# Setup of a four-layer graph network: order of the loads and of ScalarE's copies; a feed-forward half cut in chunks, with four message products behind the turns

### What is the reference?

```
h = relu(layernorm(x))                                   # setup: x, W1 and the edges are loaded
x = x + L0(h)            # L0: ((1+eps)h + sum over edges) @ W1.T, relu, @ W2.T, layernorm
h = relu(layernorm(x))
# L1: attention over edges, then
x1 = layernorm(h + a @ Wo) * ln1_g + ln1_b               # "l1a" in the kernel
f  = relu(x1 @ W1 + b1) @ W2 + b2                        # W1: 512x256, W2: 256x512
x  = x + layernorm(x1 + f) * ln2_g + ln2_b               # "l1b"
h = relu(layernorm(x))
# L2 begins with the messages (h @ Wm + bm) for every node, here times half of the next weight: 256 columns
x  = x + L2(h, edge_weight)
x  = x + L3(relu(layernorm(x)))
```

### What was edited?

The edge arrays are loaded ahead of x, and x's tile 2 alone (not tiles 2 to 4) shares a semaphore with the table K2; tiles 3 to 9 wait for the last group of loads. On ScalarE the copy of turned tile t - 2 is issued ahead of the mean of tile t, and a first Copy of one column comes before the loop. In the feed-forward half each chunk of the first product is evicted by itself, the second product's tiles 0 to 2 are issued ahead of chunk 1 and tile 3 ahead of chunk 2, the other six follow, and tile t's message is issued behind the turn of tile t + 1, where messages 4 to 9 alone wait for the last sum. The sums read PSUM banks in a new order.

```diff
@@ -271,11 +271,14 @@
             return GH * ((w + 1) % PS_N)
         def x_part(t):
-            return ("x_in0", 16) if t < 2 else ("x_in1", 32) if t < 5 else ("x_in", 9 * 16)
+            return ("x_in0", 16) if t < 2 else ("x_in1", 32) if t < 3 else ("x_in", 9 * 16)
         def m_at(t):
             return (4 * BANK + t * 256) if t < 4 else (t - 4) * 256
+
+        def l1b_bank(t):
+            return (0, 3, 0, 3, 1, 2, 0, 3, 1, 2)[t]
         def v_bank(t):
             return 4 + t % 2 if t < T - LATE_V else 5 + t % 2
...
@@ -308,14 +311,14 @@
             sp.dma_start(growI, A["dst_rows"]).then_inc(sem("rows_in"), 16)
             sp.dma_start(K1[:, :], A["k1"][:, 0:NK1]).then_inc(sem("rows_in"), 16)
-            load_x(0, 2, "x_in0")
-            sp.dma_start(ew, A["weight_cols"]).then_inc(sem("edges_in"), 16)
             sp.dma_start(dstI, A["dst_cols"]).then_inc(sem("edges_in"), 16)
             sp.dma_start(srcI, A["src_cols"]).then_inc(sem("edges_in"), 16)
+            sp.dma_start(ew, A["weight_cols"]).then_inc(sem("edges_in"), 16)
+            load_x(0, 2, "x_in0")
             sp.dma_start(wa4, A["L0_W1T"].rearrange("(k p) o -> p k o", p=P)).then_inc(sem("l0_w_in"), 16)
+            load_x(2, 3, "x_in1")
             sp.dma_start(K2, A["k2"]).then_inc(sem("x_in1"), 16)
-            load_x(2, 5, "x_in1")
-            load_x(5, T - 1, "x_in")
+            load_x(3, T - 1, "x_in")
             load_last_x()
             sp.dma_start(iota, A["iota"]).then_inc(sem("x_in"), 16)
             sp.dma_start(key_base, A["k1"][:, NK1:NK1 + 2 * NW]).then_inc(sem("x_in"), 16)
...
@@ -617,25 +620,55 @@
                     if after and t > lag:
                         after(t - lag - 1)
-            def by_chunks(st, parts, done, before=None):
-
-
-                def then(i):
-                    for j, (last, at_tile) in enumerate(((4, 4), (8, 8), (T, T - 1))):
-                        if i != at_tile:
-                            continue
-                        if j == 0:
-                            pe.wait_ge(sem(st + "_y"), T)
-                        if j == 1 and before:
-                            pe.wait_ge(sem(before), 2)
-                        pe.wait_ge(sem(st + "_ht"), last)
-                        s0, sn = CH[j]
-                        for (b0, w), name in zip(parts, done):
-                            for k in range(KF):
-                                i_ = mm(bank(b0 + j, sn), w(k), ht[:, k, s0:s0 + sn], start=k == 0, stop=k == KF - 1)
-                            if j == len(CH) - 1:
-                                i_.then_inc(sem(name), 1)
-                return then
+            def l1b_tile(t):
+
+                n = rows(t)
+                if t == 0:
+                    pe.wait_ge(sem("bias_parts"), BIAS_STEPS)
+                pe.wait_ge(sem("l1_f1_ev"), 6 if l1b_bank(t) == 2 else 2 * (t // 4 + 1))
+                if t in (2, 3):
+                    pe.wait_ge(sem("l1b_y"), t - 1)
+                if t >= 6:
+                    pe.wait_ge(sem("l1b_y"), t - 3)
+                y = bank(l1b_bank(t))[0:n]
+                mm(y, ones_row[:, 0:n], bias_parts, start=True, stop=False, skip_group_check=True)
+                for k in range(2):
+                    i = mm(y, f1t[:, k, t * P:t * P + n], w2b[:, k, :], start=False, stop=k == 1, skip_group_check=True)
+                i.then_inc(sem("l1b_mm"), 1)
+
+            def f1_chunk(j):
+
+                if j == 0:
+                    pe.wait_ge(sem("l1a_y"), T)
+                if j == 1:
+                    pe.wait_ge(sem("wz"), 2)
+                pe.wait_ge(sem("l1a_ht"), (4, 8, T)[j])
+                s0, sn = CH[j]
+                for f in range(2):
+                    for k in range(KF):
+                        i = mm(bank(3 * f + j, sn), w1b[:, k, f * P:(f + 1) * P], ht[:, k, s0:s0 + sn], start=k == 0,
+                               stop=k == KF - 1)
+                    i.then_inc(sem("l1_f1_ps"), 1)
+
+            def shift_product():
+
+                for k in range(2):
+                    i = mm(bank(6)[:, 0:2 * P], bias_col[:, 7 + k:8 + k].to_broadcast([P, P]), w1z[:, k, :, :],
+                           start=k == 0, stop=k == 1)
+                i.then_inc(sem("wz_ps"), 1)
+
+            def first_of_l1b(i):
+                if i == 4:
+                    f1_chunk(0)
+                if i == 8:
+                    l1b_tile(0)
+                    l1b_tile(1)
+                    l1b_tile(2)
+                    f1_chunk(1)
+                if i == T - 1:
+                    l1b_tile(3)
+                    f1_chunk(2)
+                    shift_product()
             def turn(st, t, src, width, ready):
                 n = rows(t)
...
@@ -808,16 +841,12 @@
             node_tiles("l1a", [KF], lambda q, k, t, n: qT[:, k, t * P:t * P + n], lambda q, k: wb4[:, k, :],
                        turned=h_block, ready="l1_x1", beside=message_weights,
-                       then=by_chunks("l1a", [(0, lambda k: w1b[:, k, 0:P]), (3, lambda k: w1b[:, k, P:2 * P])],
-                                      ["l1_f1_ps", "l1_f1_ps"], before="wz"))
-            for k in range(2):
-                i = mm(bank(6)[:, 0:2 * P], bias_col[:, 7 + k:8 + k].to_broadcast([P, P]), w1z[:, k, :, :],
-                       start=k == 0, stop=k == 1)
-            i.then_inc(sem("wz_ps"), 1)
+                       then=first_of_l1b)
+
             def message(t):
                 n = rows(t)
-                if t == 0:
+                if t == 4:
                     pe.wait_ge(sem("l1b_y"), T)
                 pe.wait_ge(sem("l1b_ht"), t + 1)
                 for k in range(KF):
...
@@ -825,21 +854,16 @@
                            stop=k == KF - 1, skip_group_check=True)
                 i.then_inc(sem("l2m_mm"), 1)
-            def messages(i):
-                for t in (range(0, i) if i == T - LAG else [i - 1]):
-                    message(t)
-
-
-            pe.wait_ge(sem("l1_f1_ev"), 2)
-            pe.wait_ge(sem("bias_parts"), BIAS_STEPS)
-            def shift_out(t):
+            for t in range(4, T + LAG):
+                if t < T:
+                    l1b_tile(t)
                 if t == LAG - 1:
                     pe.wait_ge(sem("wz"), 3)
-
-            node_tiles("l1b", [2], lambda q, k, t, n: f1t[:, k, t * P:t * P + n], lambda q, k: w2b[:, k, :],
-                       first=shift_out, turned=h_block, ready="l2_h", then=messages, bias=bias_parts)
+                if t >= LAG:
+                    turn("l1b", t - LAG, h_block, KF, "l2_h")
+                if t > LAG:
+                    message(t - LAG - 1)
             message(T - 1)
-
             def turn_sources(j, b0, done):
                 m = rows(j)
...
@@ -1235,15 +1259,16 @@
                 if t >= 2:
                     scaled("l1a", t - 2, bc1[:, 0, :], D, ybuf1)
-            dve.wait_ge(sem("wz_ps"), 3)
-            ve.tensor_copy(zb_bc, bank(6)[:, 0:2 * P]).then_inc(sem("wz"), 1)
             for t in range(T + 4):
+                if t == 4:
+                    dve.wait_ge(sem("wz_ps"), 3)
+                    ve.tensor_copy(zb_bc, bank(6)[:, 0:2 * P]).then_inc(sem("wz"), 1)
                 if t < T:
                     n = rows(t)
                     dve.wait_ge(sem("l1b_mm"), t + 1)
-                    if t == 0:
-                        dve.wait_ge(sem("l1_x1"), T)
-                    ve.tensor_tensor(y_of(t, D, ybuf1), bank(t % 4)[0:n], H[0:n, t, :], ALU.add).then_inc(sem("l1b_y"), 1)
+                    if t < 2:
+                        dve.wait_ge(sem("l1_x1"), T - 1 + t)
+                    ve.tensor_tensor(y_of(t, D, ybuf1), bank(l1b_bank(t))[0:n], H[0:n, t, :], ALU.add).then_inc(sem("l1b_y"), 1)
                     dve.wait_ge(sem("l1b_y"), t + 1)
                     spread_of_y("l1b_yn", t, D, ybuf1)
                 if 1 <= t <= T:
...
@@ -1342,12 +1367,8 @@
                 i.then_inc(sem("setup_act"), 1)
             act.wait_ge(sem("x_stats_free"), 1)
+            sc.activation(x_sq[:, 0:1], x_sq[:, 0:1], ACT.Copy)
             for t in range(T + 3):
-                if t < T:
-                    n = rows(t)
-                    act.wait_ge(sem(x_part(t)[0]), x_part(t)[1])
-                    sc.activation(H[0:n, t, :], X[0:n, t, :], ACT.Copy, scale=-1.0 / D, accum_out=x_nmean[0:n, t:t + 1])\
-                        .then_inc(sem("x_nmean"), 1)
                 if 2 <= t < T + 2:
                     u = t - 2
                     n = rows(u)
...
@@ -1358,6 +1379,9 @@
                         .then_inc(sem("h_t"), 1)
                 if t < T:
                     n = rows(t)
+                    act.wait_ge(sem(x_part(t)[0]), x_part(t)[1])
+                    sc.activation(H[0:n, t, :], X[0:n, t, :], ACT.Copy, scale=-1.0 / D, accum_out=x_nmean[0:n, t:t + 1])\
+                        .then_inc(sem("x_nmean"), 1)
                     act.wait_ge(sem("x_nmean"), t + 1)
```

(44 more changed lines are left out.)

### What did one profiled run look like?

One profiled execution on the slowest core, in us unless ns is written; L12 is line 12 of the kernel. 1 busy time (PEld: TensorE's weight loads), 2 busy tenths in 40 slices (PEclk: granted clock), 3 DMA queues, 4 the chain that ended last, 5 costly groups with the idle time before them and its releaser, 6 DMA issues.

```text
span 1175.9 us, 16886 instructions
## 1 busy us (share of the span) xinstructions
PE 1067.0 (91%) x5904; PEld 693.7 (59%) x5904; DVE 615.6 (52%) x1823; ACT 441.6 (38%) x757; POOL 145.1 (12%) x172
## 2 busy tenths in 40 slices
PE   4988977789998999899999999999988998899998
PEld 2455655545543455577777777774545896555443
DVE  6889998820486100466666656655368235500132
ACT  4601455420344300565556556552335413510000
POOL 0000000000024100233333100004237012000000
PEclk9999888789999999999999999999998998999999
DMA  5002599981010010545454200035001051000001
GB/s 163 1 0 75 168 238 248 244 261 25 0 61 0 1 36 1 156 133 153 135 152 133 90 1 1 2 111 205 1 1 45 1 181 39 37 1 1 9 36 43
DMA packets 73041, 93.63 MB, mean 80 GB/s; under 512 B 7113, under 2 KB 63120, under 8 KB 72966
## 3 DMA queue, kind: packets, MB, share of 16 engines
q1 hardware_dynamic: 72966, 92.62, 26.9%
HBM read 58.00 MB, written 34.60 MB: 79 GB/s over the span
## 4 chain that ended last, share of the span: by engine, by line
PE 75%; DVE 11%; issue 5%; DMA 4%; ACT 3%; SPq 1%; DVEq 0%; ACTq 0%
PE PS L753 7%; PE PS L585 7%; PE PS L736 7%; PE PS L552 7%; PE PS L903 7%; PE PS L708 7%; PE PS L938 6%; PE PS L679 5%; PE PS L608 5%; PE PS L524 3%; DMA edge_parts<-X 3%; DVE R L1209 2%; PE PS L665 2%; PE PS L865 2%; PE PS L885 2%
## 5 line engine op out<-in xcount | busy, mean ns | idle before, releaser
L552 PE MATMUL PS<-HT,R 125*128 125x313 bf16 x636 | 139.9, 359 | 35.4 <-ACT X L1415 14.8
L1198 DVE CUSTOM_DVE_ANT_0 HT<-PS,CD 128x1250 f32<-128x1250 f32 (+1 forms) x80 | 116.3, 1454 | 66.4 <-issue 66.4
L552 PEld LDWEIGHTS PS<-HT,R 125*128 x636 | 98.3, 172 | 77.1 <-issue 56.8
L736 PE MATMUL PS<-K,HT 128*128 128x128 f32 (+2 forms) x800 | 111.7, 278 | 15.8 <-DVE R L1209 15.0
L1519 ACT ACTIVATE HT<-HT,soft 128x1250 f32<-128x1250 f32 (+1 forms) x80 | 107.1, 1339 | 10.4 <-DVE soft L1201 3.1
L1499 ACT COPY R<-PS 128x512 f32<-128x512 f32 (+1 forms) x120 | 64.8, 575 | 120.1 <-PE PS L736 118.2
L736 PEld LDWEIGHTS PS<-K,HT 128*128 128x128 f32 (+2 forms) x800 | 83.4, 140 | 43.5 <-DVE R L1209 24.2
L1092 DVE TENSOR_SCALAR HT<-BC,HT 125x314 bf16<-125x314 f16 x316 | 92.0, 361 | 19.6 <-PE PS L552 16.9
L708 PE MATMUL PS<-R 64*128 64x512 f32 (+3 forms) x480 | 94.8, 527 | 3.1 <-DVE soft L1198 3.1
L753 PE MATMUL PS<-R 128*64 128x128 f32 (+2 forms) x1600 | 94.3, 273 | 0.0
L1415 ACT COPY X<-PS 128x626 f32<-128x626 f32 x80 | 52.3, 687 | 108.4 <-PE PS L552 81.8
(11 more groups left out here) (214 smaller groups left out, 1401.2 us busy)
## 6 DMA issues: line engine op xcount, KB each, us to landing
edge_parts<-X SPq DMA_DIRECT2D x160, 156.5 KB, 4.9
R<-edge_parts SPq DMA_DIRECT2D x60, 156.5 KB, 2.4
CD<-edge_sums SPq DMA_DIRECT2D x1, 6250.0 KB, 20.6
CD<-edge_parts SPq DMA_DIRECT2D x10, 469.5 KB, 4.7
BC<-edge_parts SPq DMA_DIRECT2D x30, 156.5 KB, 2.4
CD<-edge_parts SPq DMA_DIRECT2D x3, 1565.0 KB, 11.1
edge_sums<-R SPq DMA_DIRECT2D x20, 156.5 KB, 3.0
R<-edge_parts SPq DMA_DIRECT2D x18, 155.5 KB, 2.4
```

The source lines that it names most:

```text
L552: return mm(bank(b0 + h, QUART), stat, hot, start=first, stop=True, skip_group_check=True)
L736: m = nc.tensor.transpose(PS[0:rows(j), o:o + n], Pb[u % 2][a][0:n, j * P:j * P + rows(j)], ident[0:n, 0:n])
L1198: ve.tensor_tensor_reduce(Pb[s][a][0:n], PS[0:n, a * N:(a + 1) * N], cd[0:n, t, :], 1.0, -3e38, ALU.add, ALU.max, soft[0:n, s, a:a + 1]).t ...
```

### How long did it take before?

| | before |
|---|---|
| median of 3 runs | 1178.37 us (1176.39 to 1178.39) |
| profiled execution, its own time | 1177.67 us |
| span of the profile | 1175.9 us |
| mean granted TensorE clock | 0.97 |
| TensorE busy | 1067.0 us (91%) |
| VectorE busy | 615.6 us (52%) |
| ScalarE busy | 441.6 us (38%) |
| GpSimd busy | 145.1 us (12%) |

### Did it help?

The kernel needs nearly the same time, 0.35% less.

| | before | after |
|---|---|---|
| median (20 runs each, side by side) | 1178.47 us (1175.54 to 1181.85) | 1175.15 us (1170.98 to 1178.53) |
| ratio, 95% interval | | 0.9965 [0.9954, 0.9976] |
| profiled execution, its own time | 1177.67 us | 1173.30 us |
| span | 1175.9 us | 1171.5 us |
| TensorE / VectorE busy | 1067.0 / 615.6 us | 1063.9 / 613.4 us |

What follows compares the result with a forecast made beforehand. The prediction took TensorE, running almost without pause behind both changed stages, to set the end. It summed 4 us (setup) and 11 (feed-forward half) to 15, kept 1 to 2 back, and gave 1165 us, range 1159 to 1172.

Steps and rivals of the forecast that it cites:

- the setup: Start of the kernel: first W1 product at about 16 us, range products 3 to 5 us earlier, about 4 us gained.
- the feed-forward half: Second product, sums and messages: early products and messages let the last pairs end at 906 us, 11 us earlier.
- 1 to 2 kept back: Held back from the 15 us sum for slow-clock stretches and new waits between ScalarE's interleaved tails and TensorE.
- tile 4's sum: Feed-forward half: four second products ahead of the last chunk bring this sum to near 869.5 us instead of 873.2.
- TensorE has room there for four messages: Feed-forward half: VectorE paces the sums at 3.96 us a tile, so four messages fit on TensorE meanwhile.
- the end behind the last sum: Last sum ends near 890 us; from turn 4, six pairs and one message end at 906, at full clock.
- The rival: x tile 3 holds TensorE and ScalarE's in-order waits stall turns and chunks: 1182 us; chance 0.03 of slower by over 0.2%.

### Why was the prediction wrong?

The prediction was 1165 us (1159 to 1172), as 4 us from the setup and 11 from the feed-forward half, less 1 to 2 kept back; the kernel took 1175.15 us against 1178.47, a ratio of 0.9965 [0.9954, 0.9976].

**The main cause of the measured outcome.** The feed-forward half, from the first product with Wo to the first turn of the sources, gives nothing: it took 124.6 us instead of 123.3. ScalarE's copy of the first turned tile is queued behind a relu that waits for VectorE; the first message product waits 3.77 us for that copy; and because TensorE runs in program order, the second product of tile 8 stands behind the message, so VectorE, which paces the half, idles 3.55 us for it. With nothing moved but that copy, in every step of this loop to the step's head, the half took 117.0 us instead of 124.6 to 125.3 (1.6 us of the difference are TensorE's clock, see tile 4's sum below), and the kernel's ratio to before went from 0.9965 to 0.9926 [0.9904, 0.9948]. With the setup part of the change alone the ratio was 0.9967 [0.9951, 0.9982]: within the 2 us or so that the intervals leave open, the whole gain is the setup's. The last message ended 12.5 us later in the half than forecast: 5.9 us of this are ScalarE's order, 5.0 us a chain through the relus that the forecast left out, and 1.6 us the clock.

**Setup: about right in size, right only in part in mechanism.** Forecast: first product with W1 at about 16 us, tile 3's x about 23 us, range products 3 to 5 us earlier. Measured: 15.94, 22.05, and 3.85 us earlier. The forecast had the first product start when W1 has landed. In the trace nothing waits for W1, which landed at some 14 us; the product started right behind the turn of tile 1 (15.05 us), which stood in TensorE's order behind small products that waited for VectorE. That 16 us came out is luck in part. As the trace reads, the gain came from copying the turned tile before waiting for the next x, from the smaller load ahead of tile 2, and from ScalarE's table load of 1.28 us, which now runs at 0.73 us and not behind the wait for x; no run separates the three. The edges ahead of x gave nothing, since VectorE's wait was 2.53 + 3.21 us instead of 5.30. The edge products began 3.9 us earlier (60.1 against 64.0 us), and 2.4 us of it were left in the profile when the half began; what took the rest stays open. With the setup part alone the ratio of 0.9967 is worth 3.9 us.

**Tile 4's sum: little more than half as much, by the clock.** The forecast was that four products made early bring it 3.7 us forward. It came 2.1 us forward: 76.2 us after the first product with Wo instead of 78.3. TensorE had a hole of 1.93 us ahead of the turn before the first early product, because ScalarE now evicts chunk 0 (1.17 us) ahead of a turned tile's copy, and then met the low clock. The missing 1.6 us are the clock's: with ScalarE's copy moved, a change that acts only later, the hole was the same 1.93 us, but the granted clock stayed at 1.00 from 846 to 850 us (0.50 and 0.77 with the change), the first early product took 1.88 us instead of 2.89, and tile 4's sum came after 74.6 us, as forecast. In the other three kernels with the early products it came after 76.0 to 76.3 us. Chain after (start us, us, what; L1570 evicts chunk 0, L1479 copies a turned tile, L679 turns, L634 and L636 are the product, L636 1.72 us at full clock):

```profile
843.81 1.17 ACT R L1570 x2
844.98 0.48 ACT HT L1479
845.46 0.14 issue
845.60 1.09 PE PS L679 x4
846.69 0.43 PE PS L634
847.11 2.68 PE PS L636 x4
```

**The step that failed first: "TensorE has room there for four messages".** The forecast took the 3.96 us that VectorE needs for a tile's sum and statistics as room for one message product each. In busy time this was nearly so: product, turn and message take 4.1 us together at full clock, only the first two messages stand ahead of the last product, and with ScalarE's copy moved VectorE kept its 3.96 us a tile. But busy time says nothing about when a message's input is there. From tile 4's sum to the last sum the changed kernel took 23.6 us; with the first messages one tile later in TensorE's order it took 19.8 us, which is five tiles at 3.96: the stall costs 3.8 us. The Trainium skill, PSUM — Partial Sum Buffer, Engine vs sequencer instructions, says that the queues of ScalarE, VectorE and GpSimd are strictly first in, first out, and that matmuls start in program order. This trace agrees: tile 8's product had all it needed and started only when the 3.78 us message was through.

**The step that was mis-sized most: the end behind the last sum.** Forecast: last sum over near 890 us, last message at 906, 16 us later, because TensorE would have only six pairs of turn and message left at 2.08 us each. Measured: 23.1 us (893.0 to 916.1). The price of a pair was nearly right: the 2.08 us came from six messages and only five turns, and a pair takes 2.17 us (904.66 to 906.82 in the kernel before), which alone would have added some 0.5 us. The turns are not TensorE's to pace: turn t needs relu t, and the relus come 3.1 to 4.1 us apart (the last two 1.2), as VectorE's statistics and GpSimd's additions allow. In the changed kernel five of the messages also wait 0.6 to 1.7 us for a copy queued behind a relu two tiles on. With the copy first in the step it was 21.0 us (887.9 to 908.9), and the last relus still fell at 901.7 and 902.9; so 2.1 us of the 7.1 that were missed are ScalarE's order, and 5.0 are the chain through the relus, which the sum left out. Before the change that chain was hidden behind TensorE's backlog of messages (last relus at 907.5 and 908.7 us, last message over at 917.3); taking the backlog away uncovered it.

**Where the forecast's 12.5 us went.** The last message was to end 111.1 us after the first product with Wo (906 less 794.9) and ended after 123.6 (916.1 less 792.5): 5.4 us at the end of the last sum (95.1 against 100.5), of which 1.6 were there at tile 4's sum and 3.8 are the stall, and 7.1 us behind it.

**The rival was named but weighed too low.** ScalarE's in-order waits were in the prediction's way to a slower kernel, with 3 chances in 100 and as something that also needed the setup to fail. The setup did not fail (TensorE waited 0.28 us behind tile 3's x), and the kernel did not get slower; but these waits, 3.8 us in the stall and 2.1 us at the end, were enough to leave nothing of the half's gain.

### What carries over to other kernels?

Filling an engine's idle time with other work needs more than room: for each piece put into an in-order engine, look up when its last input is ready, which here meant reading ScalarE's program line by line to see what stands ahead of the copy, and then ask what waits behind the piece if that input is late. When a backlog is moved off the end of a stage, work out the next chain that bounds the end (here sum, statistics, scale, two additions, statistics, relu) before pricing the gain by the busy engine. Here the copy that frees another engine had to stand ahead of anything in its own engine that waits for a third: moving it was worth some 6 us of the half.

### What did the runs show of the hardware?

One stretch of layer 2, the same instructions in every kernel here, ran with or without a fall of TensorE's clock, and that decided 3 to 4 us. From the sources' first turn to the end it took 257.7 us (before), 258.1 (the changed kernel with one register operation more in the edge loops), 258.7 (ScalarE's copy at the head of its step) and 258.8 (the first messages in one batch behind the last sum), but 254.4 (after), 254.4 (the setup part alone) and 254.5 (the first messages one tile later). The difference arises in one place: the first long group of products behind this stretch (30 matmuls) starts 97.6 to 98.7 us after the sources' first turn in the first four kernels and 94.4 us after it in the other three. By windows, before and then after (us, then busy time and instructions of TensorE, of its weight loads, of VectorE, ScalarE, GpSimd; granted clock; DMA share; GB/s):

```profile
976.00:982.00 6.00, 3.82 (x30) 2.99 (x28) 3.37 (x13) 2.64 (x10) 3.93 (x8) 1.00 0.00 1
982.00:988.00 6.00, 4.15 (x19) 3.91 (x20) 1.68 (x2) 1.31 (x4) 0.00 (x0) 0.51 0.01 3
988.00:994.00 6.00, 5.75 (x20) 3.64 (x18) 3.29 (x6) 2.08 (x4) 0.00 (x0) 0.64 0.00 0
```

```profile
974.80:980.80 6.00, 3.84 (x30) 3.01 (x28) 3.35 (x13) 2.63 (x10) 3.95 (x8) 1.00 0.01 4
980.80:986.80 6.00, 4.02 (x27) 3.07 (x28) 2.63 (x3) 2.25 (x6) 0.00 (x0) 1.00 0.00 0
986.80:992.80 6.00, 4.33 (x25) 2.65 (x23) 5.25 (x12) 2.73 (x6) 0.00 (x0) 1.00 0.00 0
```

Both had been busy 3.8 us of the 6 before; one fell to 0.51, the other stayed at 1.00. The changed kernel and the same kernel with a register operation more differ in this too (254.4 against 258.1), so it is not the change that decides it. What does was not tested and stays open. It is why the two spans differ by 4.4 us although the stages that the change touches give 2.4 and take 1.3, and why such a change has to be judged by many runs and by its own stretch, not by one span.
